# The multiply by the gates in the first mixture's blocks, on GpSimd instead of VectorE

### Which function is being tuned?

```python
logits = jnp.einsum('bsd,de->bse', xn, Wr) + br
top_vals, top_idx = jax.lax.top_k(logits, K)              # K = 2 of E = 8
w = jax.nn.softmax(top_vals, axis=-1)                     # the two gates of a token
w_full = jnp.einsum('bsk,bske->bse', w, jax.nn.one_hot(top_idx, E, dtype=w.dtype))
y = jnp.zeros(x.shape[:-1] + (DOUT,), x.dtype)
for e in range(E):
    h = jax.nn.gelu(jnp.einsum('bsd,dh->bsh', xn, W1[e]) + b1[e], approximate=False)   # D 128, H 256
    y_e = jnp.einsum('bsh,hd->bsd', h, W2[e]) + b2[e]
    y = y + y_e * w_full[..., e, None]
```

### What does the change do?

In the first mixture (`last` is false) the multiply of a block's biased outputs by the gates is taken from VectorE's program and put into GpSimd's, ahead of that block's four scatters. GpSimd then waits for `yt` and for the free `ys` buffer, as VectorE did. Shapes, types and buffers stay. The second mixture keeps the order that it had.

```diff
+    def weigh(eng, i):
+        eng.tensor_tensor(ys[:, i % YB, :, :], yt[:, i % 2, :, :], Xb[:, i % XB, :, D + 1:D + 2].to_broadcast([P, 4, D]), ALU.mult).then_inc(s_ysc, 1)
+
     with nc.Block() as block:
...
         @block.gpsimd
         def _(pool):
             for i in range(NB):
+                if not last:
+                    pool.wait_ge(s_yt, i + 1)
+                    wait(pool, s_ys[i % YB], 64 * (i // YB))
+                    weigh(pool, i)
                 pool.wait_ge(s_ysc, i + 1)
                 for r in range(4):
                     pool.indirect_dma_start(y_d.rearrange("n k d -> (n k) d"), bass.IndirectOffsetOnAxis(ap=Xb[:, i % XB, r, D:D + 1].bitcast(U32), axis=0),
...
                 wait(dve, s_ysc, i - 1)
                 dve.tensor_tensor(yt[:, i % 2, :, :], ops[i % 2][:, :, :], b2b, ALU.add).then_inc(s_yt, 1)
-                dve.wait_ge(s_yt, i + 1)
-                wait(dve, s_ys[i % YB], 64 * (i // YB))
-                dve.tensor_tensor(ys[:, i % YB, :, :], yt[:, i % 2, :, :], Xb[:, i % XB, :, D + 1:D + 2].to_broadcast([P, 4, D]), ALU.mult).then_inc(s_ysc, 1)
+                if last:
+                    dve.wait_ge(s_yt, i + 1)
+                    wait(dve, s_ys[i % YB], 64 * (i // YB))
+                    weigh(dve, i)
```

### What did one profiled run look like?

One profiled execution on the slowest core, in us unless ns is written; L12 is line 12 of the kernel. 1 busy time (PEld: TensorE's weight loads), 2 busy tenths in 40 slices (PEclk: granted clock), 3 DMA queues, 4 the chain that ended last, 5 costly groups with the idle time before them and its releaser, 6 DMA issues. The chain is left out here.

```text
span 1742.0 us, 29281 instructions
## 1 busy us (share of the span) xinstructions
PE 1114.3 (64%) x10059; PEld 970.2 (56%) x10059; DVE 1129.2 (65%) x2466; ACT 1030.1 (59%) x1440; POOL 864.0 (50%) x694
## 2 busy tenths in 40 slices
PE   3777777731487770256767666767673149999960
PEld 2677777721466660145546555565563139999960
DVE  5688888652254442588999999999996213334324
ACT  5567666521465550089888787878981136666630
POOL 1012655576377774100330557575677626666660
PEclk8899888865699995578878888988886569999985
DMA  8654441111565543522211231222211155555528
GB/s 248 228 183 145 150 146 57 54 44 71 163 175 171 163 127 106 165 91 86 74 74 62 74 114 72 94 79 93 89 60 41 69 172 168 163 168 162 169 68 266
DMA packets 166116, 213.58 MB, mean 123 GB/s; under 512 B 29812, under 2 KB 121102, under 8 KB 164944
## 3 DMA queue, kind: packets, MB, share of 16 engines
q1 hardware_dynamic: 147792, 175.99, 32.2%
q0 software_dynamic: 18176, 35.72, 5.9%
HBM read 156.71 MB, written 58.56 MB: 124 GB/s over the span
## 5 line engine op out<-in xcount | busy, mean ns | idle before, releaser
L474 POOL DMA_INDIRECT y_dram<-f_ys,f_Xb x312 | 335.5, 1075 | 181.9 <-DVE f_ys L495 99.6
L1469 ACT ACTIVATE g_near<-g_s_row,g_steep 128x1024 fp8e4<-128x1024 f32 x384 | 404.4, 1136 | 14.5 <-issue 8.1
L185 POOL DMA_INDIRECT xs_dram<-r_row,r_pos x256 | 299.5, 1170 | 139.0 <-issue 77.5
L1435 PE MATMUL g_bp<-g_G,g_near 128*128 128x102 bf16 x4096 | 251.0, 235 | 173.6 <-DVE g_near L1327 173.6
L1435 PEld LDWEIGHTS g_bp<-g_G,g_near 128*128 128x128 fp8e4 x4096 | 243.2, 114 | 194.2 <-issue 193.4
L541 PEld LDWEIGHTS f_ops<-f_w,f_g 128*128 128x128 f32 x1872 | 241.6, 193 | 14.8 <-ACT f_g L577 0.9
L541 PE MATMUL f_ops<-f_w,f_g 128*128 128x128 f32 x1872 | 248.9, 277 | 0.1
L577 ACT ACTIVATE f_g<-f_hps,f_ex 128x512 f32<-128x512 f32 x234 | 160.8, 688 | 93.6 <-PE f_hps L533 93.0
L879 PE MATMUL attout<-V,Pt 128*128 128x129 f32 x1024 | 152.2, 311 | 28.4 <-DVE Pt L730 28.4
L879 PEld LDWEIGHTS attout<-V,Pt 128*128 128x128 f32 x1024 | 143.0, 223 | 29.7 <-DVE Pt L730 29.7
L1327 DVE TENSOR_TENSOR g_near<-g_near,g_mask 128x2048 uint32<-128x2048 uint32 x64 | 150.3, 2348 | 2.8 <-issue 1.3
(11 more groups left out here) (234 smaller groups left out, 2138.1 us busy)
## 6 DMA issues: line engine op xcount, KB each, us to landing
raw<-in_adj SPq DMA_DIRECT2D x64, 512.0 KB, 5.9
g_s_row<-rows_dram SPq DMA_DIRECT2D x64, 512.0 KB, 3.6
f_Xb<-xs_dram SPq DMA_DIRECT2D x78, 288.0 KB, 3.1
f_w<-in_L_ffn_W SPq DMA_DIRECT2D x78, 256.0 KB
f_yb<-y_dram SPq DMA_DIRECT2D x16, 1024.0 KB, 6.2
f_w<-in_L_ffn_W SPq DMA_DIRECT2D x78, 128.0 KB
mask_dram<-mask SPq DMA_DIRECT2D x16, 512.0 KB, 3.9
g_mask<-mask_dram SPq DMA_DIRECT2D x8, 1024.0 KB, 5.8
```

The source lines that it names most:

```text
L185: pool.indirect_dma_start(rows_d, bass.IndirectOffsetOnAxis(ap=pos[:, c % 2, k, t:t + 1], axis=0), row[:, c % RB, k, t, :], None, bounds_c ...
L474: pool.indirect_dma_start(y_d.rearrange("n k d -> (n k) d"), bass.IndirectOffsetOnAxis(ap=Xb[:, i % XB, r, D:D + 1].bitcast(U32), axis=0), ...
L1435: ins = pe.matmul(bp[h % 2][:, t // 4, (t % 4) * 6 * C:(t % 4 + 1) * 6 * C], near[:, k % 3, j, t * P:(t + 1) * P], G[:, s, j, h, :, :], st ...
L1469: ins = act.activation(near[:, k % 3, j, :], s_row[:, k % 3, :], ACT.Relu, scale=STEEP, bias=steep[:, s, j, h:h + 1], saturate=False)
```

### How long did it take before?

| | |
|---|---|
| time, median of 3 runs | 1746.69 us (1746.13 to 1752.19) |
| the profiled execution: its own time, its span | 1743.93 us, 1742.0 us |
| busy over the span: PE, DVE, ACT, POOL | 64%, 65%, 59%, 50% |
| blocks of the first mixture (first scatter to last) | 471.5 to 677.6 us |
| in 469 to 677 us, busy: PE, DVE, ACT, POOL | 144.07, 89.50, 106.30, 158.28 us |
| second mixture, GpSimd's row scatters, last start | 1692.0 us |

### What was predicted before the run?

The prediction took GpSimd's own instruction stream to bound the first mixture: 39 blocks at 1.1 us more (multiply plus about 0.1 us semaphore) give 43 us. 1746.7 + 43 = 1790 us, range 1782 to 1804 us.

### Did it help?

New time over old: 1.0368, so slower.

The changed kernel took 1813.31 us (median of 8 runs, 1805.54 to 1819.78) against 1747.3 us: slower, ratio 1.0368, 95% interval 1.0341 to 1.0396. The difference of the medians is 66 us. The profiled execution after has a span of 1817.1 us, 75 us over the one before.

What follows compares the result with a forecast made beforehand.

Steps and rivals of the forecast that it cites:

- the price of a block: First mixture, GpSimd: each block costs 1.1 us more, 5.3 us becoming 6.4 us; over 39 blocks 43 us.
- That GpSimd bounds the phase and VectorE's saving is worth nothing: First mixture: GpSimd's instruction stream sets the time; the 39 multiplies of 0.69 us taken from VectorE were off the path.
- The multiply, forecast at 0.99 to 1.12 us from half of a 1024-column one: GpSimd, each first-mixture block: 512 columns estimated at half of 1.98 us (broadcast multiply) to 2.24 us (in-place add).
- The semaphore between multiply and scatters: GpSimd, each first-mixture block: about 0.1 us between the multiply and the scatters, within the block's extra 1.1 us.
- a restart cost at this place: GpSimd, between multiply and scatter: a possible extra cost, unpriced, given as a reason for the range's upper side, 1804 us.
- That the scatters stay as they are: First mixture, GpSimd: no added time was counted for the 156 scatters, busy for 158.9 us before.
- a longer multiply beside VectorE: GpSimd's multiply while VectorE runs: might take longer, unpriced, given as a reason for the range's upper side, 1804 us.
- The wait for a free buffer: GpSimd, before each multiply: costs nothing; the buffer frees 1.3 to 2.4 us after an issue eight scatters earlier.
- The way to the other side: First-mixture scatters: DMA's descriptor rate sets the 1.27 us pace, the multiply hides, about 1746 us; chance of same 0.03.

### Why was the prediction wrong?

The forecast was slower by 43 us, 1790 us with 1782 to 1804 us; it became slower by 66 us, 1813.31 us. The direction and the bottleneck were right and the price of a block was too low: it went from 5.3 to 7.2 us in most blocks, and the forecast had 6.4 us.

**The main cause, outright.** The phase hangs on GpSimd's own stream of 156 row scatters, and the change puts three costs into its 39 blocks: the multiply, a longer gap in front of the scatter that needs it (the handover), and a longer first scatter, because it begins while VectorE is inside an instruction with two SBUF operands (the collision). From the start of GpSimd's first scatter of the phase to the end of its last, in the profiled executions, in us:

```
                                                          scatters  multiplies  gaps    sum
kernel before                                              158.9       0        47.2   206.1
before, plus one multiply per block that nothing needs     156.1      40.6      42.3   239.0
the change, with the multiply one block ahead              155.8      39.7      42.5   238.0
the change, with VectorE's remainders cut to two columns   152.8      40.7      67.3   260.8
the change                                                 168.8      40.7      66.8   276.3
```

The change adds 70.2 us to this stretch: 40.7 us of multiplies, 19.6 us of gaps and 9.9 us of longer scatters. The rows between show each cost by itself. Multiplies that nothing waits for add 33 us: 40.6 us of their own, less 4.9 us of gaps that they fill and 2.8 us by which the scatters got shorter. Making the scatter wait for it adds 25.0 us of gaps (67.3 against 42.3). Cutting VectorE's remainders takes 16.0 us off the scatters, 9.9 us that the change had added and 6.1 us of collisions that the kernel before had too.

The timed medians give the same picture: 31 us for the multiply alone (1780.31 - 1749.14), 19 us more for the change with short remainders (1798.87), 14 us more for the change (1813.31). The last of these was timed beside a kernel before of 1747.3 us, the others beside one of 1749.14 us, so the last step is uncertain by about 2 us. About half of the loss is the multiply; the other half is what its place in front of its own scatters brings with it.

**That GpSimd bounds the phase and VectorE's saving is worth nothing: right.** VectorE lost 27 us of multiplies and gained 184 us of waiting for GpSimd. The Trainium skill's page "GPSIMD Engine Reference" (section Engine selection) puts elementwise work on VectorE and calls GpSimd about two times slower in two-input operations. Here the multiply took 0.69 us on VectorE and 1.07 us on GpSimd, 1.55 times as long: the direction agrees, and for this shape the measured ratio decides.

**The multiply, forecast at 0.99 to 1.12 us from half of a 1024-column one: right.** It took 1.07 us. Net of the gap that it fills it costs 0.99 us.

**The semaphore between multiply and scatters, forecast at 0.1 us, 4 us in all: the first step that failed.** It is a gap of 0.77 us where there had been one of 0.30, and the gaps grew by 19.6 us in all. The prediction had named a restart cost at this place as a reason for its upper side, without a price. With the multiply moved one block ahead, so that no scatter waited for the instruction right before it, the gap was 0.17 us and the kernel took 1782.75 us. The 0.1 us would have fitted a GpSimd tensor operation behind another whose result it needs; one such pair in the timeline of the kernel before lies 0.08 us apart:

```profile
901.66 2.33 POOL L1132 TENSOR_TENSOR g_t<-g_Af,g_Bf 128x1088 f32<-128x1088 f32 x1
904.07 2.37 POOL L1134 TENSOR_TENSOR g_t<-g_t,g_EE 128x1088 f32<-128x1088 f32 x1
```

That price doesn't carry over to a scatter. What GpSimd does in the 0.77 us stays open.

**That the scatters stay as they are, a term put at nothing: the second step that failed.** Their busy time grew by 9.9 us. In the traces of the kernel before and of the changed kernel, a scatter that begins while VectorE is inside an instruction with two SBUF operands ends 0.84 to 0.89 us after that instruction, where an undisturbed one takes 0.97 to 1.01 us. The kernel before met this in 32 of 156 scatters, with 1.20 us on average. The change ties VectorE's burst to the multiply's end: 34 scatters begin inside such an instruction, and the first scatter of 30 blocks takes 1.50 us or more. The prediction had feared a longer multiply beside VectorE; the multiply never took more than 1.09 us, and it was the scatter that grew. With VectorE's remainders cut to two columns all first scatters took 1.00 to 1.01 us and the kernel 1798.87 us. The Trainium skill's page "SBUF — State Buffer" (section SBUF: two separate sides) says that GpSimd and a VectorE instruction with two SBUF inputs contend for a shared pair of ports under an exclusive lock, when the GpSimd operation reads SBUF, and that the later one blocks fully. The traces agree for a scatter that begins second, and the bias add, with an operand in PSUM, lengthened none of the 8 scatters that began inside it. They don't bear it out in the other order: in the kernel before, 82 VectorE instructions with two SBUF operands began while a scatter was under way and took 0.42 to 0.72 us, like the rest of them (0.42 to 0.73 us). There the measurement decides: nothing held them up.

**The wait for a free buffer, forecast at nothing: right.** GpSimd's multiply waited for no landing in the changed kernel. The working was a little narrow: in the kernel before, VectorE's multiply came 1.2 to 2.9 us after the last scatter of the block three before, and 4.3 and 3.7 us after it in the first two cases. Eight more scatters took over 10 us, so the step doesn't hang on it.

**The way to the other side, that the DMA side sets the even pace of 1.27 us from scatter to scatter and would hide the multiply: refuted.** A multiply that nothing waits for already costs 31 us, and behind it the scatters follow each other as before. All that it could hide in was one gap of 0.30 us per block.

The profiled executions differ by 75 us and the medians by 66 us: the one of before lies below its median and the one of after near the top of a range of 14 us. Why the changed kernel's times spread that far stays open.

### What carries over to other kernels?

Before work is moved to an engine that issues scatters, price three things from the trace: the operation there, the gap when a scatter must wait for the instruction right in front of it, and what the other engine will be running at that moment. If the work must move, put it one block ahead of its use: the same 39 multiplies then cost 34 us (1782.75 against 1749.14 us) and not 66. And an engine that is freed by the end of another's instruction starts its burst at a fixed offset, so collisions that had wandered (32 scatters of 1.20 us on average, and no first scatter of a block lengthened) can all fall on one place and grow (here the first scatter of 30 of 39 blocks, at 1.50 us).

### What did the hardware show that I had not expected?

- A scatter behind a GpSimd tensor operation starts 0.17 us after it if it needs nothing from it, and 0.77 us after it if it waits for its semaphore; behind another scatter it starts after 0.30 us.
- In the traces before and after, VectorE lengthened a scatter only where its instruction with two SBUF operands was under way when the scatter began. Right at the start there is a margin: in two of the experiments' traces a scatter that began 0.03 or 0.04 us after such an instruction was not lengthened. In the kernel before, 14 scatters had such an instruction begin 0.00 to 0.10 us after them; all 14 took 0.97 us.
- GpSimd's multiply can hold up VectorE, though it was not itself lengthened. Once in the changed kernel VectorE's remainder of 256 columns, begun at 487.15 us, took 2.03 us instead of 0.42 us and ended 0.29 us after GpSimd's multiply (487.81 to 488.89 us). VectorE had time to spare, so this cost nothing.
